# Attention inside tokens: values evicted straight into diagonal blocks, and two score blocks placed between the value projections

### What is the reference?

```python
def _L1_attn_ref(hidden_states, wq, bq, wk, bk, wv, bv, wl, bl):
    B, S, E = hidden_states.shape          # 4, 256, 512
    H, D = 32, 16
    q = (hidden_states @ wq.T + bq).reshape(B, S, H, D)
    k = (hidden_states @ wk.T + bk).reshape(B, S, H, D)
    v = (hidden_states @ wv.T + bv).reshape(B, S, H, D)
    scores = jnp.einsum('bshd,bstd->bsht', q, k) / np.sqrt(D)
    probs = jax.nn.softmax(scores, axis=-1)
    return jnp.einsum('bsht,bstd->bshd', probs, v).reshape(B, S, E)
...
    x = x + _L1_attn_ref(_layernorm(x, axis=-1), L1_attn_wq, ...)
```

### What does the change do?

`values` is gone. `value_blocks` becomes one tile for all 256 positions; GpSimd clears it whole and adds the ones of each batch's own rows, and the evictions of the value projections write into its diagonal. The scores banks are now the `turns` pair and the second pair of `quad`, so no scores bank is a projection bank. `scores(0)` and `scores(1)` stand behind the second and third chunk of the value projections, `softmax(0)` and `exponent(0)` behind the evictions of the third, and in the loop `scores(m + 2)` stands ahead of `weigh(m)`. ScalarE masks its share of the first two blocks' queries ahead of all value evictions. `w` moves out of the space that is reused and `context` into it.

```diff
+    SCORED_AFTER = (1, 2)
...
-        values = sb("values", [P, SEQ, WIDE])
-        value_blocks = sb("value_blocks", [P, RING, QC, BLOCK, B, WIDE])
+        value_blocks = sb("value_blocks", [P, SEQ, B, WIDE])
+        w = Pair(nc, ctx, f"{name}_w", [P, KC, D])
...
-        score_of = lambda m: core.quad[:, m % 2 * QC:(m % 2 + 1) * QC, :]
+        score_of = lambda m: core.scores if m % 2 else core.turns
...
-                       values[batch * H:(batch + 1) * H, :, d])
+                       value_blocks[batch * H:(batch + 1) * H, :, batch, d])
```

On GpSimd:

```diff
-                pool.memset(values[:, :, DH:WIDE], 1.0).then_inc(ones_ready, 1)
+                pool.memset(value_blocks[:], 0.0).then_inc(blank, 1)
                 pool.wait_ge(consts_loaded, 64)
+                pool.wait_ge(blank, 1)
+                for b in range(B):
+                    ins = pool.tensor_scalar(value_blocks[:, :, b, DH], value_blocks[:, :, b, DH], own[:, 1, b:b + 1], None,
+                                             ALU.add)
+                ins.then_inc(blank, 1)
...
-                def place_values(m):
...
-                mask_queries(0)
-                mask_queries(1)
                 for m in range(BLOCKS):
-                    place_values(m)
-                    if m + RING < BLOCKS:
-                        mask_queries(m + RING)
+                    mask_queries(m)
```

On VectorE, in the loop over the projections and behind it:

```diff
+                            if n == use_of(V, 0, 0):
+                                dve.wait_ge(blank, 2)
...
+                        elif c == SCORED_AFTER[0] + 1:
+                            softmax(0)
+
+                turn(0)
+                for m in range(1, BLOCKS):
                     softmax(m)
                     turn(m)
```

On ScalarE; `exponent(m)` is the wait and the exponential that stood in the loop, with `mask_queries(m + RING)` behind them, and `copy_out(m)` is as before:

```diff
+                mask_queries(0)
+                mask_queries(1)
+                act.wait_ge(blank, 2)
                 for c in range(KC):
...
-                    if c in (1, 2):
-                        mask_queries(c - 1)
+                    if c == SCORED_AFTER[0] + 1:
+                        exponent(0)
+                exponent(1)
                 for m in range(BLOCKS):
-                    act.wait_ge(shifted_ready, m + 1)
-                    act.activation(probs[:, m % 2, :], shifted[:, m % 2, :], ACT.Exp).then_inc(probs_ready, 1)
                     if m + RING < BLOCKS:
-                        mask_queries(m + RING)
-                    if m:
-                        copy_out(m - 1)
-                copy_out(BLOCKS - 1)
+                        exponent(m + RING)
+                    copy_out(m)
```

On TensorE; `project(j, c)` is the body of the old loop, and the two waits of its end stood in `scores(0)`:

```diff
+                for j in range(3):
+                    for c in range(KC):
+                        project(j, c)
+                        if j == V and c in SCORED_AFTER:
+                            scores(SCORED_AFTER.index(c))
+                pe.wait_ge(proj_free, use_of(3, 0, 0) + RING)
+                pe.wait_ge(v_moved, KC * HALVES)
                 for m in range(BLOCKS):
-                    if m + 1 < BLOCKS:
-                        scores(m + 1)
+                    if m + RING < BLOCKS:
+                        scores(m + RING)
                     weigh(m)
```

More of the change, by code:

```diff
@@ L2282, in head_attention @@
         spread = [sb(f"spread_{n}", [P, H, HALF]) for n in "qk"]
-        context = sb("context", [B * WIDE, H, SEQ])
-        values = sb("values", [P, SEQ, WIDE])
         query_blocks = sb("query_blocks", [P, RING, BLOCK, B, H])
-        value_blocks = sb("value_blocks", [P, RING, QC, BLOCK, B, WIDE])
+        value_blocks = sb("value_blocks", [P, SEQ, B, WIDE])
+        w = Pair(nc, ctx, f"{name}_w", [P, KC, D])
         with ExitStack() as until_projected:
@@ L2289, in head_attention @@
             hT = Pair(nc, until_projected, f"{name}_hT", [P, KC, T])
-            w = Pair(nc, until_projected, f"{name}_w", [P, KC, D])
             raw = early("raw", [P, KC, D])
             stage = early("stage", [P, KC, T])
+        context = sb("context", [B * WIDE, H, SEQ])
         shifted = sb("shifted", [P, RING, QC * D])
@@ L2309, in head_attention @@
         spread_loaded = [sem(f"spread_{n}_loaded") for n in "qk"]
-        ones_ready = sem("ones_ready")
+        blank = sem("blank")
         queries_act = sem("queries_act")
         queries_pool = sem("queries_pool")
-        values_placed = sem("values_placed")
         score_ready = sem("score_ready")
@@ L2434, in lower_w @@
                         .then_inc(w_ready, 1)
[L2436 to L2455, removed]
                 def softmax(m):
@@ L2473, in turn @@
                         .then_inc(probsT_ready, 1)
-                for m in range(BLOCKS):
+                norm.vector(dve, lambda i: lower_w(0, FIRST_W.index(i)) if i in FIRST_W else None)
+                dve.wait_ge(consts_loaded, 64)
+                for j in range(3):
+                    scale = float(DH) ** -0.5 if j == 0 else 1.0
+                    for c in range(KC):
+                        if j == 1:
+                            dve.wait_ge(to_dram[c], 16)
+                        for i in range(HALVES):
+                            n = use_of(j, c, i)
+                            bank = core.proj[n % 2]
+                            if n == use_of(V, 0, 0):
+                                dve.wait_ge(blank, 2)
+                            dve.wait_ge(proj_ready, n + 1)
+                            if j < V:
+                                ins = dve.tensor_scalar(stage[:, c, i * D:(i + 1) * D], bank[:, :], bias[:, j, c:c + 1],
+                                                        scale, ALU.add, ALU.mult)
+                            else:
+                                for source, own_bias, out in value_places(c, i, bank, (2, 3)):
+                                    ins = dve.tensor_scalar(out, source, own_bias, None, ALU.add)
+                            ins.then_inc(proj_free, 1)
+                        if j < V:
+                            lower_w(j + 1, c)
+                        elif c == SCORED_AFTER[0] + 1:
+                            softmax(0)
+                turn(0)
+                for m in range(1, BLOCKS):
                     softmax(m)
@@ L2522, in mask_queries, with exponent, copy_out @@
                     ins.then_inc(queries_act, 1)
+                def exponent(m):
+                    act.wait_ge(shifted_ready, m + 1)
+                    act.activation(probs[:, m % 2, :], shifted[:, m % 2, :], ACT.Exp).then_inc(probs_ready, 1)
+                    if m + RING < BLOCKS:
+                        mask_queries(m + RING)
+                def copy_out(m):
+                    for s in range(QC):
+                        act.wait_ge(out_ready, m * QC + s + 1)
+                        at = s * HALF + m * BLOCK
+                        act.copy(context[:, :, at:at + BLOCK].rearrange("p h t -> p t h"),
+                                 by_token(core.outp[s][0:B * WIDE, :])).then_inc(out_copied, 1)
+                mask_queries(0)
+                mask_queries(1)
+                act.wait_ge(blank, 2)
                 for c in range(KC):
@@ L2530, in _ @@
                         ins.then_inc(v_moved, 1)
-                    if c in (1, 2):
-                        mask_queries(c - 1)
-                def copy_out(m):
-                    for s in range(QC):
-                        act.wait_ge(out_ready, m * QC + s + 1)
-                        at = s * HALF + m * BLOCK
-                        act.copy(context[:, :, at:at + BLOCK].rearrange("p h t -> p t h"),
-                                 by_token(core.outp[s][0:B * WIDE, :])).then_inc(out_copied, 1)
+                    if c == SCORED_AFTER[0] + 1:
+                        exponent(0)
@@ L2550, in _, with project @@
             @block.tensor
             def _(pe):
[L2552 to L2567, removed]
+                def project(j, c):
+                    pe.wait_ge(w_ready, j * KC + c + 1)
+                    for i in range(HALVES):
+                        n = use_of(j, c, i)
+                        pe.wait_ge(proj_free, n + 1)
+                        if n - RING >= use_of(V, 0, 0):
+                            pe.wait_ge(v_moved, n - RING - use_of(V, 0, 0) + 1)
+                        for k in range(KC):
+                            at, them = slice(c * P, (c + 1) * P), slice(i * D, (i + 1) * D)
+                            last = product(pe, core.proj[n % 2][:, :], w.hi[:, k, at], w.lo[:, k, at],
+                                           hT.hi[:, k, them], hT.lo[:, k, them],
+                                           start=(k == 0), stop=(k == KC - 1))
+                        last.then_inc(proj_ready, 1)
@@ L2571, in scores @@
                         pe.wait_ge(spread_loaded[1], 16 * B * QC * KC)
-                        pe.wait_ge(proj_free, use_of(3, 0, 0) + RING)
-                        pe.wait_ge(v_moved, KC * HALVES)
                     pe.wait_ge(queries_act, m + 1)
@@ L2588, in weigh @@
                     for s in range(QC):
-                        pe.wait_ge(values_placed, m * QC + s + 1)
```

(13 more changed lines are left out.)

### What did one profiled run look like?

The page is one execution under the profiler, slowest core; times in us unless marked ns, Lnnn a source line. Parts: engine busy times, 40 slices in busy tenths (PEclk is TensorE's granted clock), DMA queues, the critical chain, the costliest instruction groups (busy, mean ns, idle before and its releaser), DMA issues. The chain is left out here.

```text
span 2517.3 us, 39184 instructions
## 1 busy us (share of the span) xinstructions
PE 2370.0 (94%) x13576; PEld 2007.1 (80%) x13576; DVE 1445.7 (57%) x2894; ACT 1093.2 (43%) x2565; POOL 918.5 (36%) x954
## 2 busy tenths in 40 slices
PE   7999999999999999979999999799899979999977
PEld 5888888888888888758888888588679967888855
DVE  5666666666666666666666666532443255666654
ACT  4444444444444444455544444300234225556531
POOL 6333333333333323225343342222117525455432
PEclk9999999999999999989999999899895579999988
DMA  4111111100111110021111100110150020000011
GB/s 135 41 41 40 40 40 40 37 21 27 40 40 40 40 40 9 9 77 59 43 50 42 42 33 1 63 53 19 36 149 1 1 65 14 22 23 13 1 26 38
DMA packets 83903, 97.42 MB, mean 39 GB/s; under 512 B 9056, under 2 KB 60384, under 8 KB 83808
## 3 DMA queue, kind: packets, MB, share of 16 engines
q1 hardware_dynamic: 83808, 96.15, 12.8%
HBM read 89.84 MB, written 6.29 MB: 38 GB/s over the span
## 5 line engine op out<-in xcount | busy, mean ns | idle before, releaser
L107 PE MATMUL quad<-self_w_lo,self_hT_hi 128*128 128x512 f32 (+1 forms) x1024 | 353.2, 345 | 0.0
L109 PE MATMUL quad<-self_w_hi,self_hT_hi 128*128 128x512 f32 (+1 forms) x1024 | 346.3, 338 | 0.0
L108 PE MATMUL quad<-self_w_hi,self_hT_lo 128*128 128x512 f32 (+1 forms) x1024 | 345.8, 338 | 0.0
L392 POOL TENSOR_TENSOR self_ms<-self_ss,self_epsilon 128x4 f32<-128x4 f32 x128 | 69.0, 539 | 546.3 <-DVE self_ss L465 542.0
L108 PEld LDWEIGHTS quad<-self_w_hi,self_hT_lo 128*128 128x128 f32 x1024 | 195.0, 190 | 24.0
L107 PEld LDWEIGHTS quad<-self_w_lo,self_hT_hi 128*128 128x128 f32 x1024 | 195.1, 191 | 23.8
L109 PEld LDWEIGHTS quad<-self_w_hi,self_hT_hi 128*128 128x128 f32 x1024 | 194.7, 190 | 21.4
L543 ACT ACTIVATE self_sq<-self_tok 128x512 f32<-128x512 f32 x128 | 80.7, 631 | 291.3 <-DVE self_tok L458 291.3
L554 ACT ACTIVATE self_probs<-quad,self_nmax 128x256 f32<-128x256 f32 x256 | 121.3, 474 | 187.5 <-DVE self_nmax L474 187.5
L1522 POOL TENSOR_SCALAR latent_probs<-latent_probs,latent_rsum 128x320 f32<-128x320 f32 x128 | 137.3, 1084 | 170.0 <-DVE latent_rsum L1580 170.0
L604 PE MATMUL quad<-self_kT,self_qT 128*128 128x256 f32 x512 | 150.5, 381 | 3.6 <-ACT self_probs L554 2.8
(11 more groups left out here) (329 smaller groups left out, 6561.3 us busy)
## 6 DMA issues: line engine op xcount, KB each, us to landing
self_raw<-in_L_attn_Wq_dram SPq DMA_DIRECT2D x16, 512.0 KB, 3.9
self_raw<-in_L_attn_Wk_dram SPq DMA_DIRECT2D x16, 512.0 KB, 4.9
self_raw<-in_L_attn_Wv_dram SPq DMA_DIRECT2D x16, 512.0 KB, 5.9
self_raw_o<-in_L_attn_Wo_dram SPq DMA_DIRECT2D x16, 512.0 KB, 6.5
context_raw_q<-in_L_xattn_q_dram SPq DMA_DIRECT2D x8, 1024.0 KB, 5.5
context_raw_o<-in_L_xattn_o_dram SPq DMA_DIRECT2D x8, 1024.0 KB, 5.2
experts_raw<-in_L_experts_dram SPq DMA_DIRECT2D x8, 1024.0 KB, 5.3
latent_raw<-in_L_xattn_q_dram SPq DMA_DIRECT2D x4, 768.0 KB, 4.8
```

Source lines behind the costliest of these rows:

```text
L107: pe.matmul(out, a_hi, b_lo, start=start, stop=False)
L108: pe.matmul(out, a_lo, b_hi, start=False, stop=False)
L109: return pe.matmul(out, a_hi, b_hi, start=False, stop=stop)
```

### How long did it take before?

| what | value |
|---|---|
| median of 3 runs | 2522.77 us (2520.68 to 2523.41) |
| the profiled execution's own time | 2519.34 us |
| its span | 2517.3 us |
| TensorE busy | 2370.0 us, 94% of the span |
| VectorE, ScalarE, GpSimd busy | 57%, 43%, 36% |

### What happened to the run time?

The edit hardly moved the run time (-0.27%).

| kernel | median | ratio to the kernel before |
|---|---|---|
| before | 2521.53 us (7 runs) | |
| changed | 2512.84 us (2511.5 to 2520.16, 7 runs) | 0.9973, 95% interval 0.9961 to 0.9985 |
| changed, second series | 2515.69 us (2510.99 to 2518.43, 11 runs; before 2521.01) | 0.9978, 0.9969 to 0.9987 |

The change makes the kernel faster by a quarter of a per cent: 0.0027 x 2521.5 = 6.8 us in the first series, 0.0022 x 2521.0 = 5.5 us in the second. The ratio is not the quotient of the two medians, which lie 8.7 us and 5.3 us apart.

A forecast was written before the change was run, and what follows sets the result against it. TensorE was taken to set the time, with the seam on its path. Moved scores, less masking and transfer delays, with about 3 us idle left, were estimated to bring the first weighing 5.5 us earlier: 2517.3 us, range 2506 to 2525 us.

The forecast's parts named there:

- GpSimd's placing of values ends no wait of TensorE: In the loop, TensorE is busy 15.00 of 15 us and GpSimd 12.21 us; taking the placing away alone brings nothing.
- The seam, from the last value projections to the first weighing: Evictions until 1897 us, 3.7 us idle, then two score blocks of 14 us; first weighing forecast most likely 5.5 us earlier.
- the high clock of the moved blocks: Between value projections: if the moved scores run at the high level, they take perhaps half of 7 us each.
- the slowing of the projections behind them: Between value projections: if not at the high level, the moved scores keep 7 us and slow the projection behind them.
- The idle time behind the projections: Before the remaining scores: the last eviction still leaves about 3 us idle; the first scores idled 3.7 us before.
- The 5.5 us: Most likely amount by which the first weighing of the loop's remaining work comes earlier, in a range of 1 to 9 us.
- ScalarE's masks first, 2.5 us of delay: At the value projections: ScalarE masks queries ahead of its evictions, about 2.5 us of delay.
- The keys' transfer, 1 us: At the first moved scores: the keys' transfer may cost them 1 us.
- The clearing would end between 1837 and 1850 us: GpSimd's clearing of 17408 numbers a partition ends ahead of the queries' transfer at 1856 us and first eviction at 1869 us.
- the 4 ns each: Slower case: clearing at GpSimd's masking rate ends near 1880 us, holds up evictions and masks; 2529 us; slower had 0.16.
- The wide stride: Value evictions into the diagonal: part of the slower case, the wider stride slows the evictions; with slow clearing, 2529 us.
- The loop keeps the low clock: Six scores and eight weighings behind the first weighing stay at the low clock; a far larger gain would need the high one.

### Why was the prediction right?

The prediction was 2517.3 us, 5.5 us below the 2522.77 us that it knew, with a range of 2506 to 2525 us and 0.50 for faster by over 0.2%. Measured were 2512.84 us, 6.8 us below the kernel before by the ratio, and 5.5 us in a second series.

**Main cause.** Two blocks of scores start right behind a projection, while TensorE's clock is still at its high level of 2.4 GHz, instead of behind an idle wait, at 1.2 GHz. The granted clock in them was 0.99 and 0.83 and not 0.50. They take 3.7 and 4.35 us instead of about 6.9 us each from start to start, 5.7 us less, and the third block 0.7 us less in this trace (nothing less in a second one). Of these 6.4 us the projections behind them pay back 3.8 us, as they now start at the low clock. The moved masks of ScalarE are the smaller part: they end the projections 1.1 us later but shorten the wait behind them by 2.2 us. 6.4 - 3.8 - 1.1 + 2.2 = 3.7 us, and the stage, from its first GpSimd instruction to its first back transpose, took 211.9 us instead of 215.7 us. With scores and masks both put back and the straight eviction kept, the blocks took 7.04 us each again and the stage 215.0 us. No run moved the masks alone: the split between scores and masks is read from the traces.

**GpSimd's placing of values ends no wait of TensorE, so removing it brings nothing: right in the stage.** Evicting the values straight into the diagonal, with scores and masks as before, gave ratios of 0.9989 and 0.9994 (second interval 0.9983 to 1.0004), while the kernel before against itself gave 0.9993. The new order of scores with GpSimd still placing values gave the stage its whole gain (211.8 us).

**The seam, from the last value projections to the first weighing: right in direction, one term mis-sized.** The prediction took the high clock of the moved blocks and the slowing of the projections behind them for alternatives: either half of 7 us, or 7 us and a slow projection. The traces showed both at once. A projection matmul starts 0.43 us before the next at the low clock and 0.23 us at the high one, so each slow one costs 0.20 us. How many are slow where the stage's projections begin differs between executions of one kernel, 6 or 14, so two traces with 14 there are compared. The projections of the changed kernel end 107.7 us after the stage's start and those of before 94.7 us: +13.0 us. In these 13.0 us lie the two blocks (3.7 + 4.35 = 8.1 us) and 19 slow matmuls behind them (3.8 us). The rest, 1.1 us, is ScalarE's masking ahead of the evictions: a longer wait of TensorE (2.6 us instead of 0.4) and 7 slow matmuls behind it, less a later wait of 2.3 us that is gone. The idle time behind the projections fell from 5.3 to 3.1 us (about 3 us was forecast), because ScalarE begins the last evictions 2.3 us before the last projection matmul starts, not 0.35 us, with no masks in their way. The two blocks of 13.8 us behind it are gone: 13.0 - 2.2 - 13.8 = -3.0 us. The third block still gets 0.7 us from the high clock. That makes 3.7 us, and the stages differ by 215.7 - 211.9 = 3.8 us. The 5.5 us that were forecast for this term are thus 3.7 us in these traces.

**The 5.5 us were not the sum of their own terms, and in part luck.** At half of 7 us for each moved block, with 2.5 and 1 us of delay and idle time of 3 us instead of 3.7, the terms give 14 + 0.7 - 7 - 3.5 = 4.2 us, and 7.7 us without the delays. With blocks that keep 7 us they give a loss of 2.8 us, which "1 to 9 us earlier" leaves out. That the measured gain of the whole kernel met the forecast is luck to the extent that the stage gave less, as told below.

**ScalarE's masks first, 2.5 us of delay: somewhat less.** In the kernel with both blocks directly behind the last projection, the projections end 96.24 us after the stage's start; with scores and masks as before and the values straight in the diagonal they end after 94.38 us. That is 1.9 us: a wait of TensorE that is 2.2 us longer and 7 slow matmuls behind it (1.4 us), less a later wait of about 2.2 us that is gone, with 0.5 us in small differences.

**The keys' transfer, 1 us: nothing.** The first block started 0.32 us after the start of the last projection matmul before it (1884.38 to 1884.70 us), without a wait.

**The clearing would end between 1837 and 1850 us: it ended earlier,** with the ones at 1834.0 us. The upper end scales 0.55 us for 256 numbers to 17408, 2.1 ns each; the clearing took 14.63 us, 0.84 ns each, and far from the 4 ns each at which the prediction saw a slower kernel. The wide stride did not slow ScalarE's evictions (5.72 us for 8, 5.79 us before).

**The loop keeps the low clock: right.** Six blocks of scores and eight of weighing took 101.1 us in the changed kernel and 102.0 us before, at a granted clock of 0.50 with TensorE always busy. Nearly all of the difference is the third block's start.

**What stays open.** The runs gave 5.5 and 6.8 us by the ratio. The traces of the stage gave 3.8 us for the pair that begins with 14 slow matmuls and 2.3 us for the pair that begins with 6. The rest, 2 to 4 us, was found in no stage: the time ahead of the stage was 1797.9 to 1801.4 us and the time behind its first back transpose 501.9 to 505.9 us in eight traces, and neither goes with the kernel. The kernel before against itself gave 1.8 us, so scatter may account for much of it, but that was not shown.

### What carries over to other kernels?

Small matmuls that run at the low clock are worth trying directly behind dense ones. Here the first such block ran at the high clock in all of its 3.7 us, and behind the last projection two blocks also filled the wait for the last evictions. Behind the last dense block they did better than between two, where the dense matmuls that followed had a slow start. The stage took 207.7 us, not 211.0 and 211.9 us; the ratios, 0.9960 and 0.9973 and 0.9978, say the same, but their intervals overlap. And when a gain is a quarter of a per cent, read it from the stage in several traces, with the clock's state at the stage's start beside it, and time the old kernel against itself.

### What did the runs show of the hardware?

- TensorE's clock fell without idle time. In the kernel with both blocks behind the last projection, the score matmuls (64 x 128 weights, 32 columns) of the first two blocks followed each other and the projections without a gap, and the first three blocks took 3.6, 5.6 and 7.0 us: the granted clock went from 1.00 over 0.64 to 0.50 (its stretches 1895.70 to 1899.30, 1899.30 to 1904.90 and 1905.40 to 1912.40 us). From 1912.40 to 2005.00 us it was 0.50 with TensorE busy for all of the 92.6 us. A full busy share in the profile thus stood beside the low clock.
- Projection matmuls of 512 columns started every 0.427 us at the low and every 0.227 us at the high level. The Trainium skill, page "TensorE: Matmul & The Clock Gate", section "Wait — 56ns, not 53.3ns?", gives 426.7 ns and 215.7 ns for 512 columns; the trace agrees at the low level and has 5% more at the high one.
- How many projection matmuls are slow after an idle time differs between executions of one kernel: 6 and 14 at the stage's first projections in two traces of the kernel before, and the same two numbers in two of the changed one. The same page of the Trainium skill, section "What's actually happening", says that one kernel shows different counts of cold matmuls at its start from run to run; these traces show the same at a stage's start. At 0.20 us each, that moved the projections that follow by 1.6 us.
- GpSimd cleared 17408 f32 numbers a partition in 14.63 us. Evictions of 32 x 256 numbers took as long with 4-byte numbers 272 bytes apart as 68 bytes apart: 5.53 and 5.52 us for 8 on VectorE, 5.72 and 5.79 us on ScalarE.
